# A four-layer graph network: GpSimd's batch loop written out, with constant waits at the gathers and no addition ahead of them

## What was changed

The loop over batches 1 to 7 in GpSimd's program becomes a Python loop, so that the code of all eight batches is written out and every wait has a constant value. The addition on `idle` goes, with its tile, its semaphore and the wait for it; so does a second wait on `gather_free` for 1. The set-up is reordered slightly: the clearing of `quad_bits` takes the place of that of `idle`, and the counts of `diag_ready` are one lower.

```diff
@@ GpSimd's program
-            nc.gpsimd.memset(idle[:, :], 0.0).then_inc(diag_ready, 1)
-
-            pool.wait_ge(diag_ready, 2)
+            nc.gpsimd.memset(quad_bits[:, :], 0.0).then_inc(diag_ready, 1)
             pool.wait_ge(consts_ready, 2)
             for m in (ident_bf, ident):
                 nc.gpsimd.affine_select(out=m[:, :], in_=m[:, :], compare_op=ALU.not_equal, fill=1.0, base=0,
                                         pattern=[[-1, P]], channel_multiplier=1).then_inc(diag_ready, 1)
-            nc.gpsimd.memset(quad_bits[:, :], 0.0).then_inc(diag_ready, 1)
             for k in range(QUAD):
-                pool.wait_ge(diag_ready, 5 + k)
+                pool.wait_ge(diag_ready, 4 + k)
...
                 pool.wait_ge(index_ready, b * T + t + 1)
-                nc.gpsimd.tensor_tensor(idle[:, 1:2], idle[:, 0:1], idle[:, 0:1], ALU.add)\
-                  .then_inc(idle_done, 1)
-
-
-                pool.wait_ge(gather_free, 1)
                 pool.wait_ge(gather_free, b * T + t + (t < 2))
-                pool.wait_ge(idle_done, b * T + t + 1)
                 for k in range(S):
                     nc.gpsimd.indirect_dma_start(
                         out=gathered[:, t % SLOTS, k * C:(k + 1) * C], out_offset=None, in_=rows,
...
             pool.wait_ge(table_stored[1], 16 * (B - 1))
-            with pool.Fori(1, B) as b:
+            for b in range(1, B):
                 for t in range(T):
                     gather(b, t, table)
@@ TensorE's program
-            pe.wait_ge(diag_ready, 9)
+            pe.wait_ge(diag_ready, 8)
```

More of the change, by code:

```diff
@@ L177, in graph_layers @@
         index = sb("index", [P, T, KV], U32)
-        idle = sb("idle", [1, 2])
         gathered = sb("gathered", [P, SLOTS, S * C])
@@ L266, in graph_layers @@
         index_ready = sem("index_ready")
-        idle_done = sem("idle_done")
         gather_free = sem("gather_free")
```

## The program it belongs to

```python
h = jnp.maximum(_layernorm(x, axis=-1), 0.0)
x = x + _L0_gnn_ref(adj, h, L0_gnn_W, L0_gnn_b)
...                                    # three attention layers, each x = x + layer(h, adj, ...)

def _L0_gnn_ref(A, X, W, b):
    B, N, C, OUT, S = (4, 1024, 128, 128, 25)
    mask = A != 0
    scores = jnp.where(mask, -jnp.arange(N, dtype=jnp.float32), neg_inf)
    vals, idx = jax.lax.top_k(scores, S)
    feats = jax.vmap(lambda x, i: x[i])(X, idx)
    feats = jnp.where((vals > neg_inf)[..., None], feats, neg_inf)
    agg = feats.max(axis=2)
    degree = mask.sum(axis=-1)
    agg = jnp.where((degree <= S)[..., None], jnp.maximum(agg, 0.0), agg)
    h = jnp.concatenate([X, agg], axis=-1)
    return jax.nn.relu(jnp.einsum('bnf,fo->bno', h, W) + b)
```

## The kernel as it stood

| what | value |
|---|---|
| time, median of 3 runs | 2433.92 us (2431.68 to 2435.02) |
| the profiled execution's own span | 2423.5 us |
| GpSimd (POOL) busy | 1654.8 us, 68% |
| VectorE (DVE) busy | 1665.0 us, 69% |
| TensorE (PE) busy | 1344.3 us, 55% |
| ScalarE (ACT) busy | 1040.4 us, 43% |
| chain that ended last | POOL 68%, issue 22%, PE 4% |
| that chain by line | POOL gathered L418 67%, POOL idle L410 1% |

### Profiler output for the unedited kernel

How to read it: one execution, slowest core, us unless ns; L and a number is a source line. 1 busy time by engine, 2 the same in 40 slices (tenths; PEclk the granted TensorE clock), 3 DMA queues, 4 the chain that set the end, 5 groups by cost and what they waited for, 6 DMA issues and landing times.

```text
span 2423.5 us, 47541 instructions
## 1 busy us (share of the span) xinstructions
PE 1344.3 (55%) x17749; PEld 1111.0 (46%) x17749; DVE 1665.0 (69%) x4752; ACT 1040.4 (43%) x2065; POOL 1654.8 (68%) x1677
## 2 busy tenths in 40 slices
PE   0110046855766446845767445845667446764777
PEld 0010034744655434734656434734546335643665
DVE  7443368956896578956897578956898488954463
ACT  1420035533565245533475245533475244633373
POOL 4777777777787777777787777877787777772000
PEclk9975567866887667867878667867878757876788
DMA  4743343234323343234323443235313442231000
GB/s 142 163 79 69 60 76 66 58 68 97 78 41 78 74 81 65 55 68 96 77 41 70 82 81 67 53 68 96 77 42 67 82 72 58 44 59 30 1 3 10
DMA packets 104220, 163.11 MB, mean 67 GB/s; under 512 B 28571, under 2 KB 70181, under 8 KB 103973
## 3 DMA queue, kind: packets, MB, share of 16 engines
q0 software_dynamic: 51200, 104.96, 25.7%
q1 hardware_dynamic: 52772, 54.87, 7.3%
HBM read 151.33 MB, written 8.39 MB: 66 GB/s over the span
## 4 chain that ended last, share of the span: by engine, by line
POOL 68%; issue 22%; PE 4%; DVE 2%; ACT 2%; DMA 1%; SPq 1%; POOLq 0%; ACTq 0%; DVEq 0%
POOL gathered L418 67%; PE ps_acc L1127 2%; ACT edges L858 1%; PE ps_acc L1132 1%; POOL idle L410 1%; PE ps_acc L1087 1%; SPq L345 0%; DMA adj_in<-in_adj_dram 0%; DVE cols L625 0%; DVE cols L614 0%; ACT cols L912 0%; PE ps_x L1013 0%; DVE agg L541 0%; DVE edges L575 0%; DMA gathered<-h_table,index 0%
## 5 line engine op out<-in xcount | busy, mean ns | idle before, releaser
L418 POOL DMA_INDIRECT gathered<-h_table,index x1600 | 1639.2, 1025 | 519.3 <-issue 468.1
L1127 PE MATMUL ps_acc<-part,edges 128*128 128x66 bf16 (+1 forms) x9216 | 828.9, 225 | 137.9 <-DVE edges L573 110.8
L541 DVE TENSOR_REDUCE agg<-gathered 128x128 f32<-128x3200 f32 x64 | 359.4, 5616 | 416.5 <-DMA gathered<-h_table,index 416.5
L1132 PE MATMUL ps_acc<-npart,mask 128*128 128x129 bf16 (+1 forms) x6144 | 623.6, 212 | 0.4 <-issue 0.4
L1127 PEld LDWEIGHTS ps_acc<-part,edges 128*128 128x128 bf16 x9216 | 529.4, 99 | 176.0 <-DVE edges L573 88.9
L912 ACT ACTIVATE cols<-ps_acc,e 128x33 f32<-128x33 f32 (+1 forms) x768 | 195.9, 369 | 602.2 <-PE ps_acc L1132 569.4
L1132 PEld LDWEIGHTS ps_acc<-npart,mask 128*128 128x128 bf16 x6144 | 435.4, 100 | 35.8 <-issue 0.5
L573 DVE TENSOR_TENSOR edges<-edges,mask 128x1024 bf16<-128x1024 bf16 x352 | 223.5, 687 | 32.9 <-ACT edges L858 32.9
L858 ACT ACTIVATE edges<-ps_s,s_steep 128x1024 bf16<-128x1024 f32 x192 | 207.3, 1203 | 0.0
L1001 PE MATMUL ps_small<-quad_bits,mask_next 128*128 128x32 bf16 x512 | 23.6, 181 | 297.5 <-DVE top_int L524 290.0
L1013 PE MATMUL ps_x<-ident,h 128*128 128x128 f32 x256 | 81.6, 402 | 183.7 <-ACT h L816 182.5
(11 more groups left out here) (124 smaller groups left out, 1857.9 us busy)
## 6 DMA issues: line engine op xcount, KB each, us to landing
adj_in<-in_adj_dram SPq DMA_DIRECT2D x64, 512.0 KB
gathered<-h_table,index POOLq DMA_INDIRECT x1600
edges<-in_x_dram SPq DMA_DIRECT2D x8, 512.0 KB, 6.0
h_table<-edges SPq DMA_DIRECT2D x8, 512.0 KB, 3.2
x_next<-in_x_dram SPq DMA_DIRECT2D x8, 512.0 KB, 5.7
h<-h_table SPq DMA_DIRECT2D x8, 512.0 KB, 4.2
out_dram<-xc SPq DMA_DIRECT2D x16, 256.0 KB
w_sb<-in_L_gnn_W_dram SPq DMA_DIRECT2D x1, 128.0 KB
```

Source lines behind the costliest of these rows:

```text
L418: nc.gpsimd.indirect_dma_start(out=gathered[:, t % SLOTS, k * C:(k + 1) * C], out_offset=None, in_=rows, in_offset=bass.IndirectOffsetOnAx ...
L541: nc.vector.tensor_reduce(agg[:, t, :], gathered[:, t % SLOTS, :].rearrange("p (k c) -> p c k", k=S), AX.X, ALU.max).then_inc(gather_free, 1)
L1127: nc.tensor.matmul(acc[:, g * 2 * D1:(g + 1) * 2 * D1], edges[:, g0 + g, j, t * P:(t + 1) * P], part[:, k, at:at + 2 * D1], start=(j == g ...
L1132: ins = nc.tensor.matmul(acc_v[:, :, 1, :], mask[:, j, t * P:(t + 1) * P], npart[:, k, at:at + HG * D1].rearrange("p (h d) -> p h d", h=HG ...
```

## Timing with the edit

Faster: a run takes 1.6% less time than it did.

The changed kernel takes 2394.91 us (median of 4 runs, 2391.8 to 2397.32) against 2433.77 us before: ratio 0.9843, 95% interval 0.9831 to 0.9854, or 38.9 us less. The prediction was 2390 us, range 2384 to 2414.

A forecast was written before the change was run, and what follows sets the result against it. The prediction took GpSimd to bound the kernel until its last gather. From 2433.9 us it took 47.5 us saved at the tile seams and added 3 us for two waits: about 2390 us, between 2384 and 2414.

The forecast's parts named there:

- GpSimd bounds the kernel until its last gather, so what its stream saves reaches the end.: Gather stream: lists and slots are always ready, so savings reach the end, up to VectorE's 42.2 us wait per batch.
- The most that can be saved is 47.5 us: At 64 tile seams: additions and waits around them, 66.7 us, give way to plain gaps of 0.30 us, 19.2 us.
- about 3 us of it go to the two waits that now sit at the gathers: At the gathers: two constant waits, already met, may cost something to step over, estimated 0.05 us per tile.
- Writing the loop out costs or saves little: Batch loop: the first batch, already written out, shows the same seam times as one inside the loop; no overhead to win.
- The way to a slower kernel that the prediction named: Fetching 1,400 straight-code gathers lengthens each gap by 0.06 us, adding 84 us, about 2471 us; slower by over 0.2%: chance 0.08.
- the milder miss: At gathers behind a wait: each starts 0.35 us later than one behind a gather, giving 2412 us.
- The sum: Whole kernel: 2433.9 us less 47.5 us saved at seams plus 3 us for the waits, about 2390 us.

## Review

### Why the prediction was right, and the term that it lacked

**The main cause.** At each of the 64 tiles the gathers had waited for a tiny addition on their own engine to end. The addition took 0.18 us, but the next gather began 0.80 us after its end, where a gather behind a gather begins after 0.30 us. With the loop and the additions left in place and this one wait taken away (the wait for the slot, long met, went ahead of the addition), the kernel took 2398.73 us against 2431.14 us, ratio 0.9869: 32 of the 39 us. The additions themselves bring the rest: 493.9 us pass between gathers with additions that nobody awaits and 487.6 us without any, 6.3 us or 0.10 us per tile.

**"GpSimd bounds the kernel until its last gather, so what its stream saves reaches the end."** Right. VectorE still waits for gathered rows in every batch's turn (37.7 us, from 42.2), and no gather waited for a slot: the maximum that frees one ended at least 20 us before it was wanted in the kernel before, and still 19 us after. The work behind the last gather took the same 220 us in both profiles.

**"The most that can be saved is 47.5 us, and about 3 us of it go to the two waits that now sit at the gathers."** Right in kind, both terms a little off. The idle time ahead of the additions was 28.1 - 27.0 = 1.1 us in all, where the prediction took 64 x 0.03 = 1.9, so the most was 46.7 us. The time between gathers fell by 46.4 us, from 534.0 to 487.6. No row stood behind the 3 us for the two waits, and they cost about 0.3: the gap at a seam reads 0.31 us, as elsewhere.

**"Writing the loop out costs or saves little."** Right, and tested apart: with the loop written out and the additions kept, 2431.01 us against 2431.14 us, ratio 0.9998 (0.9988 to 1.0009). The way to a slower kernel that the prediction named, instruction fetch for 1,400 gathers in straight code, did not come, nor did the milder miss of a gather that starts late behind a wait.

**The term that was missing.** The sum took the 1,600 gathers to keep their length. They took 1656.6 us, where the profile of before has 1639.2 us and that of the kernel with only the loop written out 1645.4 us. The 46.4 us therefore brought 38.9 us, and the prediction of 2390 us was 4.9 us too low. With the two waits at what they cost, the same sum would have given about 2387 us, so part of the closeness is luck: one error offset part of the other.

The gathers that grew are those that meet VectorE's bf16 minima, which it runs singly or up to eight and more back to back. At a place that recurs in every batch from the second on, the gather that starts inside a run of eight was held until 0.8 us behind the run. It had started 0.94 us into the run before (in six of the seven batches) and started 0.24 us into it after the change, and took 5.48 us instead of 4.77. Counting what each gather of over 1 us takes above 0.945 us, this held time was 128.0 us before, 133.8 us with only the loop written out, and 142.4 us after. Of it 98.8, 103.3 and 112.6 us fall on gathers that overlap minima. The two kernels whose additions nobody awaits have 112.0 and 111.5 us there. So each of the three kernels with short seams has 8 to 9 us more than the one with the loop alone written out: the shift is lasting, and it is the term that was missing. Half of the 9 us is that one gather in each of the seven batches, 4.8 us in all, and most of the rest falls on gathers that meet a single minimum, of which 14 instead of 2 were long.

The rest of the growth of 17.4 us belongs to executions and not to the change. In batch 1 of the profile of before a run of eight and a run of five let gathers pass that the same runs held in all other batches, which accounts for 4.5 us. Typical gathers also read 2 ns longer in the profile after the change, 3 us over them all, while the run with the other form of the minimum, whose GpSimd program is the same, has the old length.

That the minima set the length was shown by stretching them: with the minimum issued in a form that takes 1215 instead of about 690 ns, the longest gathers went to 9.80 us, the held time to 291 us, and the kernel from 2394.9 to 2556.2 us. But a run does not always hold a gather to its end: in the runs that stand behind the instruction with which VectorE writes the tile `npart`, gathers started and ended within the run, in 0.94 to 1.1 us as a rule and in 1.56 to 1.97 us with the longer minima. What decides between the two is open.

Two sections of the Trainium skill bear on this. "Perfetto Trace Analysis", section "GPSIMD Engine Instruction", says that an instruction goes from a wait queue to the cores only when all its semaphores are satisfied, and that a semaphore update propagates after the end of its instruction. The trace agrees in kind: a gather that awaited the addition began 0.80 us after its end, one that did not began 0.15 us after it. "SBUF — State Buffer", section "SBUF: two separate sides", says that VectorE and GpSimd share a port pair under an exclusive lock, held for the whole instruction and taken by a VectorE operation in a two-port mode, or by one with two SBUF inputs, the latter only against a GpSimd operation that reads SBUF. The gathers take their indices from a tile in SBUF. The runs agree in which instructions hold gathers: both forms of the minimum, each with two SBUF inputs, do, while the three-operand instruction whose large input comes from PSUM, and the maximum with one SBUF input, ran beside gathers of 0.94 to 0.96 us. They differ in how long: 26 to 28 gathers of each profile sat out not one instruction but the rest of a run of three to eight, up to 9.80 us, and the measurement decides. That the lock is the mechanism is not shown by these runs.

### What to carry to other kernels

When one engine's stream of short operations is the bound, look at the start-to-start time across each seam, not at the busy time of what stands there: here 0.18 us of addition cost 0.71 us per tile, nearly all of it in a wait of the engine on itself, and no longer waiting for its end took away most of the cost without removing the addition or touching the loop. The loop on the engine, with its computed wait values, cost nothing here (2431.14 us with it, 2431.01 us without), so writing it out was worth nothing by itself. And price a saving in such a stream of gathers as net of what VectorE's minima do to it: here a shift of 0.7 us decided how much of a run a gather had to sit out, and some 9 of the 46 us were lost again.

### What the runs showed of the hardware that I had not expected

A gather that starts within a back-to-back run of VectorE's two-input minima can be held for the rest of the run and not only for the instruction that is under way: 4.77 to 5.49 us for a run of 4.9 us, and 9.80 us for a run of 9.16 us. Each profile has 26 to 28 gathers held to the end of a run of three or more, and about as many that get in before the end (in the kernel with the longer minima 49); the latter stand almost all behind one particular VectorE instruction, and the reason is open. Gathers that meet minima lose 99 to 113 us in this way in these kernels, over twice what the change saved, and turning the minimum into a three-operand instruction does not help: it takes 1215 ns and holds the gathers as well. An addition of one element that nobody waits for costs only 0.10 us between two gathers.
